# Graph layer with residual and layer norm: batch loops written out, the boundary normalisation split, and the degrees counted by a tree of adds

**Profiler page.** One profiled execution on the slowest core, in us unless ns is written; L12 is line 12 of the kernel. 1 busy time (PEld: TensorE's weight loads), 2 busy tenths in 40 slices (PEclk: granted clock), 3 DMA queues, 4 the chain that ended last, 5 costly groups with the idle time before them and its releaser, 6 DMA issues.

```text
span 1700.2 us, 22939 instructions
## 1 busy us (share of the span) xinstructions
PE 1654.6 (97%) x7220; PEld 1354.6 (80%) x7220; DVE 1165.2 (69%) x2093; ACT 830.7 (49%) x1220; POOL 437.9 (26%) x260
## 2 busy tenths in 40 slices
PE   8899999999999999999999999999999999999998
PEld 6677778888788887888878888788887888888887
DVE  7699987666676666766666666666666666676665
ACT  6555558343473335634356433663346543384341
POOL 3311116111251112511134111341114311152111
PEclk9899999999999999999999999999999999999999
DMA  5345423222232222322223222232212322233221
GB/s 179 116 170 174 166 88 118 75 75 75 70 106 81 87 69 70 106 80 75 73 72 105 75 84 71 76 99 87 75 63 87 100 75 81 69 93 99 76 68 38
DMA packets 84507, 154.99 MB, mean 91 GB/s; under 512 B 9376, under 2 KB 9632, under 8 KB 84384
## 3 DMA queue, kind: packets, MB, share of 16 engines
q1 hardware_dynamic: 65952, 119.96, 21.3%
q10 hardware_dynamic: 18432, 33.43, 6.7%
HBM read 119.80 MB, written 33.55 MB: 90 GB/s over the span
## 4 chain that ended last, share of the span: by engine, by line
PE 84%; DVE 11%; issue 4%; ACT 1%; DVEq 0%; ACTq 0%; POOL 0%; POOLq 0%
PE agg_ps L278 49%; PE cross_ps L245 12%; PE main_ps L251 11%; PE main_ps L253 11%; DVE deg_part L459 3%; DVE x_raw L441 1%; DVE stats L481 1%; DVE mj L451 1%; DVE r L479 1%; DVE x_df L444 1%; DVE r L473 1%; DVE mi L451 1%; PE main_ps L230 0%; DVE W_lo L427 0%; ACT cross L327 0%
## 5 line engine op out<-in xcount | busy, mean ns | idle before, releaser
L278 PE MATMUL agg_ps<-mj_hi,adjT 128*128 128x512 f32 x2048 | 796.8, 389 | 0.0
L278 PE MATMUL agg_ps<-mj_lo,adjT 128*128 128x512 f32 x2048 | 796.7, 389 | 0.0
L209 POOL TENSOR_TENSOR mi<-mi,bias 128x512 f32<-128x512 f32 x128 | 213.6, 1669 | 1032.4 <-DVE mi L451 1032.4
L351 ACT ACTIVATE adjT<-adjT 128x2048 fp32r<-128x2048 int8 x112 | 214.7, 1917 | 497.4 <-PE agg_ps L278 497.4
L278 PEld LDWEIGHTS agg_ps<-mj_hi,adjT 128*128 128x128 f32 x2048 | 384.6, 188 | 79.9
L278 PEld LDWEIGHTS agg_ps<-mj_lo,adjT 128*128 128x128 f32 x2048 | 384.6, 188 | 79.8
L251 PE MATMUL main_ps<-W_hi,x_hi 128*128 128x512 f32 x1016 | 399.3, 393 | 0.0
L253 PE MATMUL main_ps<-W_lo,x_lo 128*128 128x512 f32 x1016 | 398.6, 392 | 0.0
L479 DVE TENSOR_TENSOR r<-agg_ps,r 128x512 f32<-128x512 f32 x128 | 88.5, 692 | 323.7 <-PE agg_ps L278 323.2
L444 DVE SCALAR_TENSOR_TENSOR x_df<-x_raw,x_hi 128x512 fp32r<-128x512 f32 x254 | 299.7, 1180 | 8.7
L245 PE MATMUL cross_ps<-W_df,x_df 128*128 128x512 f32 x1016 | 279.7, 397 | 20.6 <-DVE x_df L444 20.2
(11 more groups left out here) (39 smaller groups left out, 590.1 us busy)
## 6 DMA issues: line engine op xcount, KB each, us to landing
x_raw<-in_xt SPq DMA_DIRECT2D x128, 256.0 KB, 2.6
r<-in_x SPq DMA_DIRECT2D x128, 256.0 KB, 2.8
out<-r SPq DMA_DIRECT2D x127, 256.0 KB, 2.0
x_raw<-in_xt ACTq DMA_DIRECT2D x126, 256.0 KB, 2.7
adj_in<-in_adjt SPq DMA_DIRECT2D x64, 256.0 KB, 4.1
r<-in_wt SPq DMA_DIRECT2D x4, 256.0 KB, 5.6
mj<-in_xt SPq DMA_DIRECT2D x2, 256.0 KB, 3.9
x_raw<-in_wt SPq DMA_DIRECT2D x2, 256.0 KB, 4.3
```

The lines of the kernel that those rows point to most:

```text
L209: pool.tensor_tensor(mi[i % 2][:, :], mi[i % 2][:, :], bias[:, :], ALU.add).then_inc(mib_ready, 1)
L278: last = nc.tensor.matmul(agg_ps[i % 2][:, :], adjT[i % 2][:, j, :], part[:, j, :], start=(j == 0 and part is mj_hi), stop=(j == NT - 1 an ...
L351: nc.scalar.activation(adjT[i % 2][:, :, :], adjT8[:, :, i * P:(i + 1) * P], ACT.Copy).then_inc(adjT_ready, 1)
```

**Starting point.**

| what | before |
|---|---|
| median of the timed runs | 1701.91 us |
| span of the profiled execution | 1700.2 us |
| TensorE busy | 1654.6 us (97%) |
| VectorE busy | 1165.2 us (69%) |
| ScalarE / GpSimd busy | 830.7 us (49%) / 437.9 us (26%) |
| TensorE busy in 40 to 100, 100 to 160 us | 50.5, 55.6 of 60 us |
| TensorE busy in 310 to 360 us | 50.0 of 50 us |
| pitch of an aggregation tile in the first batch (reduces start at 221.22 and 232.41 us) | 11.2 us |
| pitch of a projection step later (cross matmuls start at 288.28 and 291.00 us) | 2.72 us |
| TensorE waits for x_df | 20.2 us, 12 times, the longest 3.2 us |

**Task.**

```python
Wi, Wj = (W[:, :Din], W[:, Din:])
mi = jnp.einsum('bkd,od->bko', x, Wi)
mj = jnp.einsum('bkd,od->bko', x, Wj)
a = adj.astype(x.dtype)
deg = a.sum(axis=1)
out = deg[None, :, None] * (mi + b) + jnp.einsum('ij,bjo->bio', a, mj)
x = _layernorm(x + out)      # (x - mean) / sqrt(var + 1e-5), last axis
```

**Change tried.** The loop over batches becomes straight code on all engines. At the end of each batch but the last VectorE makes the statistics of tile 15 only, and its normalisation follows after the first combine and split of the next batch; ScalarE takes the next batch's first cross result ahead of that tile's square root, and widens block 1 of the adjacency after the next batch's first self projection. The reduce of 2048 elements a partition becomes a tree: two adds of 512 columns, one of 512, one of 256, one of 128; deg_part and ones become fp32r, the degree matmul has two PSUM banks, and it stands in the middle of the aggregation. GpSimd widens the first four adjacency chunks during the first projections, and ScalarE the next four in the first aggregation step. The two VectorE operations on each chunk of W's self half go to one tile each, tiles 4 to 11.

```diff
-        def over_batches(eng, batch):
-            batch(0)
-            with eng.Fori(1, NB - 1) as bt:
-                batch(bt)
-            batch(NB - 1)
...
+            for bt in range(NB):
+                batch(bt)
...
+            def widen_first(k):
+                pool.wait_ge(adj_loaded[k], 16)
+                pool.tensor_copy(adjT[0][:, 4 * k:4 * k + 4, :],
+                                 adj_in[k][:, :].rearrange("p (a d) -> p a d", a=4)).then_inc(adj_wide, 1)
...
                     if not (zero and t < NATIVE):
                         rest_of_mj(NT * bt + t, t)
+                    if zero and t in (5, 7, 9, 11):
+                        widen_first((t - 5) // 2)
...
             def degree(i):
                 pe.wait_ge(deg_part_ready, i + 1)
-                if i:
-                    pe.wait_ge(deg_ready, i)
-                nc.tensor.matmul(deg_ps[:, 0:2], deg_part[i % 2][:, :], ones[:, :],
+                if i >= 2:
+                    pe.wait_ge(deg_ready, i - 1)
+                nc.tensor.matmul(deg_ps[i % 2][:, 0:2], deg_part[i % 2][:, :], ones[:, :],
                                  start=True, stop=True).then_inc(deg_in_psum, 1)
...
                 for j in range(NT):
+                    if zero and j == NT // 2:
+                        degree(i)
...
                 for i in range(NT):
-                    if zero:
-                        degree(i)
                     project(STEPS * bt + NT + i, NT + i, zero)
                     aggregate(bt, i, zero)
...
                 def step(st, middle):
                     q = first_step + st
-                    take_cross(q, st)
+                    if zero or st:
+                        take_cross(q, st)
...
-                    if zero and t >= NT - 2 * AB:
-                        widen_chunk(t - (NT - 2 * AB))
                 for i in range(NT):
                     m = base + i
                     step(NT + i, False)
+                    if zero and i == 0:
+                        act.wait_ge(adj_wide, 4)
+                        for k in range(4):
+                            widen_chunk(4 + k)
+                    if not zero and i == 0:
+                        widen(1, 0)
                     if zero:
                         keep(i)
...
+                    elif i == NT - 2 and not final:
+                        act.wait_ge(agg_done, m + 1)
+                        widen(0, i + 1 if zero else 0)
+                        root(m)
+                    elif not final:
+                        take_cross(first_step + STEPS, STEPS)
+                        root(m)
...
             def count(i):
+                flat = adjT[i % 2][:, :, :].rearrange("p j i -> p (j i)").bitcast(fp32)
                 dve.wait_ge(adj_wide, 4 * i + 4)
+                for h in range(2):
+                    lo = 2 * h * DO
+                    if i:
+                        dve.wait_ge(deg_part_ready, i)
+                    nc.vector.tensor_tensor(tally[:, h, :], flat[:, lo:lo + DO], flat[:, lo + DO:lo + 2 * DO],
+                                            ALU.add).then_inc(tally_step, 1)
+                dve.wait_ge(tally_step, 4 * i + 2)
+                nc.vector.tensor_tensor(tally[:, 0, :], tally[:, 0, :], tally[:, 1, :],
+                                        ALU.add).then_inc(tally_step, 1)
+                dve.wait_ge(tally_step, 4 * i + 3)
+                nc.vector.tensor_tensor(tally[:, 0, 0:2 * P], tally[:, 0, 0:2 * P], tally[:, 0, 2 * P:4 * P],
+                                        ALU.add).then_inc(tally_step, 1)
+                dve.wait_ge(tally_step, 4 * i + 4)
                 if i >= 2:
                     dve.wait_ge(deg_in_psum, i - 1)
-                nc.vector.tensor_reduce(deg_part[i % 2][:, :],
-                                        adjT[i % 2][:, :, :].rearrange("p j i -> p i j").bitcast(fp32),
-                                        AX.X, ALU.add).then_inc(deg_part_ready, 1)
+                nc.vector.tensor_tensor(deg_part[i % 2][:, :], tally[:, 0, 0:P], tally[:, 0, P:2 * P],
+                                        ALU.add).then_inc(deg_part_ready, 1)
...
                     split_x(q + 2, t + 2)
-                    if zero and t in (3, 5, 7, 9):
-                        order = DK + (t - 3) // 2
-                        split_w(W_ORDER[order], order)
+                    if t == 0:
+                        normalise(base - 1, GT - 1, False)
+                    if zero and 4 <= t < 4 + 2 * DK:
+                        order = DK + (t - 4) // 2
+                        if t % 2 == 0:
+                            rest_of_w(W_ORDER[order], order)
+                        else:
+                            difference_of_w(W_ORDER[order], order)
...
                     residual(m, i, bt, zero)
-                    normalise(m, i % GT, i % 2, final and i == NT - 1)
+                    statistics(m, i % GT, i % 2)
+                    if final or i < NT - 1:
+                        normalise(m, i % GT, final and i == NT - 1)
```

More of the change, by code:

```diff
@@ L13, in bass_adj_resnorm @@
     ACT = mybir.ActivationFunctionType
-    AX = mybir.AxisListType
     NB, N, D = x.shape
@@ L60, in bass_adj_resnorm @@
         adj_in = [sb(f"adj_in{s}", [P, DO], i32) for s in range(AB)]
-        deg_part = [sb(f"deg_part{s}", [P, P], fp32) for s in range(2)]
+        deg_part = [sb(f"deg_part{s}", [P, P], fp32r) for s in range(2)]
+        tally = sb("tally", [P, 2, DO], fp32)
         bias = sb("bias", [P, DO], fp32)
         deg = sb("deg", [P, NT], fp32)
-        ones = sb("ones", [P, 2], fp32)
+        ones = sb("ones", [P, 2], fp32r)
         warm = sb("warm", [P, P], bf16)
@@ L76, in bass_adj_resnorm @@
         agg_ps = [pb(f"agg_ps{s}") for s in range(2)]
-        deg_ps = pb("deg_ps")
+        deg_ps = [pb(f"deg_ps{s}") for s in range(2)]
         w_stage = [r[0], r[1], r[2], r[3], mi[0], mi[1], x_raw[0], x_raw[1]]
@@ L105, in bass_adj_resnorm @@
         adj_kept = sem("adj_kept")
+        tally_step = sem("tally_step")
         deg_part_ready = sem("deg_part_ready")
@@ L160, in batch @@
             def batch(bt):
-                zero, final = is_first(bt), is_last(bt)
+                zero, final = bt == 0, bt == NB - 1
                 base = NT * bt
@@ L165, in batch @@
                         continue
-                    if zero and t > NT - 2 * AB and t <= NT - AB:
-                        load_chunk(AB + t - (NT - 2 * AB) - 1)
+                    if zero and t in (7, 9, 11, 13):
+                        load_chunk(AB + (t - 7) // 2)
                     q = STEPS * bt + t
@@ L191, in batch @@
                         sp.dma_start(out_tiles[m], r[i % GT][:, :]).then_inc(out_stored[i % GT], 16)
-            over_batches(sp, batch)
+            for bt in range(NB):
+                batch(bt)
             for u in range(GT):
@@ L199, in _ @@
             pool.memset(warm[:, :], 0.0).then_inc(zeroed, 1)
-            pool.memset(ones[:, :], 1.0).then_inc(zeroed, 1)
+            pool.memset(ones[:, :].bitcast(fp32), 1.0).then_inc(zeroed, 1)
             def rest_of_mj(m, t):
@@ L211, in batch @@
             def batch(bt):
-                zero = is_first(bt)
+                zero = bt == 0
                 for t in range(NT):
@@ L219, in batch @@
                     add_bias(STEPS * bt + NT + i, i)
-            over_batches(pool, batch)
+            for bt in range(NB):
+                batch(bt)
         @block.tensor
@@ L299, in _ @@
                 project_native(n)
-            over_batches(pe, batch)
+            for bt in range(NB):
+                batch(bt)
         @block.scalar
@@ L402, in batch @@
                     step(NT + i, False)
+                    if zero and i == 0:
[4 more added lines that the diff above has]
+                        widen(1, 0)
                     if zero:
                         keep(i)
-                    if not (final and i >= NT - 2):
+                    if i + 2 < NT:
                         act.wait_ge(agg_done, m + 1)
-                        if zero and i + 2 < NT:
+                        if zero:
                             for k in range(3):
@@ L412, in batch @@
                         else:
-                            widen((i + 2) % NT, i + 1 if zero else 0)
+                            widen(i + 2, 0)
                             root(m)
+                    elif i == NT - 2 and not final:
[5 more added lines that the diff above has]
+                        root(m)
                     else:
                         root(m)
-            over_batches(act, batch)
+            for bt in range(NB):
+                batch(bt)
             act.wait_ge(norm_ready, TILES + 1)
@@ L424, in _, with rest_of_w @@
         def _(dve):
-            def split_w(c, order):
+            def rest_of_w(c, order):
                 dve.wait_ge(w_hi_ready, order + 1)
@@ L428, in split_w, with difference_of_w @@
                                         ALU.subtract).then_inc(w_lo_ready, 1)
```

(21 more changed lines are left out.)

**Effect.** Faster: a run takes 2.4% less time than it did.

The changed kernel takes 1662.03 us (median of four runs, 1660.66 to 1662.43) against 1701.89 us for the kernel before; the ratio is 0.9764, 95% interval 0.9748 to 0.9781. The profiled execution spans 1660.6 us instead of 1700.2 us, and TensorE is busy for 99% of it instead of 97%.

The account below looks back on a forecast made before the run. TensorE was taken to bound all but the first batch's aggregation, where VectorE does. Gains of 21 (edges), 15 (tree), 5 (first projection), 2 (W, widening) and 1 (normalisation) sum to 44 us: 1702 - 44 = 1658 us, range 1649 to 1668.

Parts of the forecast that it names:

- The sum of 44 us: Whole kernel: forecast gains of 21 + 15 + 5 + 2 + 1 us, taking 1702 us to 1658 us.
- Straight code gives back what the back edges cost, 21 us: Five taken loop edges: TensorE idles about 2.7 us at each, four add 1.8 us of low clock; straight code recovers all.
- The fear that straight code would stall for want of instructions: Six more straight-code batches: instructions arrive late, three pauses a batch of 4.5 us add 81 us, 1739 us; slower: chance 0.02.
- The split normalisation gives 1 us or less: Batch boundary: normalisation in two parts takes tile 2's x_df off the last wait, gaining 1 us or less.
- The tree makes VectorE's tile 10.2 us and gives 15 us: First batch's aggregation: VectorE's tile falls from 11.2 to some 10.2 us, still above TensorE's 9.98; 15 x 1.0 us gained.
- The first projection isn't held, 4 us and 1 us of clock: First batch: the first reduce, 3.54 us, and its degree matmul no longer hold the first projection; 4 us plus about 1.
- W in single tiles and the widening on GpSimd, 2 us net: First projections: spread W operations and widening taken from ScalarE give some 3 us; 1 us returns through block 2's late widening.

**Why the prediction was right, and which terms were off.**

The forecast was 1658 us, the time is 1662.03 us. The sum of 44 us had the right two pillars: the loop's back edge and the pitch of the first batch's aggregation. It was 4 us too large, and all of that lies in batches 1 to 7: there 22 us were forecast and the traces show 16.7 us (19.35 us from the loop, less 2.6 us with the split normalisation). For the first batch 22 us were forecast and 22.8 us came, partly by luck, since misses on single terms offset one another.

**The main cause, in three parts.** Writing out the loop, counting the degrees with a tree of adds in place of a reduce, and taking the degree matmul away from ahead of the projection made the kernel faster. With the loop alone written out the kernel before went from 1700.8 to 1683.2 us (ratio 0.9893), and with the reduce put back in place of the tree the changed kernel went from 1662.0 to 1678.0 us. With the degree matmul alone put back ahead of the projection it took 1670.0 us.

TensorE's first cross matmul starts at a different time in each trace (the last paragraph of this section). Counted from the fifth cross matmul on, so that this drops out, the reduce costs the first batch 15.3 us and the degree matmul's old place 8.2 us. With 0.35 us from the first projections they add up to 23.9 us. Counted from the first cross matmul, the first batch got 24.1 us shorter (from 234.89 to 210.79 us); the later start took 1.3 us of it back.

**Straight code gives back what the back edges cost, 21 us.** Right in mechanism, a little large in size. In the kernel before VectorE stood 2.6 to 2.9 us at each of five taken edges, after its last operation of the batch and before its first of the next, and at the two boundaries without a taken edge it did not. Written out, the same order of work has no pause, and batches 1 to 7 got 19.35 us shorter. What remained are waits of 0.24 us at each boundary and two mid-batch waits of 0.78 us; the kernel before has one such wait too. The five batches behind a taken edge took 20.5 us more than five times 203.65 us, so the 21 us were right for the edges themselves, and the second mid-batch wait takes 1.1 us of it back. The fear that straight code would stall for want of instructions did not come true: TensorE's list of waits has nothing from batch 1 on but x_df, VectorE doesn't pause at any boundary, and the instruction queues moved fewer packets (58 and 44) than with the loop (72 and 51).

That the pause is the load of instructions is inferred, from the same sign at all ten taken edges of two traces (the kernel before, and the changed kernel with its loop put back): one packet of an instruction queue starts 0.5 to 0.9 us into the pause, and the pause ends 1.6 to 1.8 us after that packet, later where the packet is later. The Trainium skill, "Advanced Engine Details and Errata", section ISA Cache, gives engines other than TensorE 32 KB for instructions, two lines of 256 each; by that, a loop body that the two lines can't hold would be loaded again at each turn. The trace agrees in so far as VectorE, with some 260 counted instructions a batch (2093 in eight) beside its waits, pauses at the edge when such a packet moves, and that queue moves six packets of 8 KB from one edge to the next, 49 KB. Whether they are all VectorE's isn't shown, and no run here varied the length of the body.

**The split normalisation gives 1 us or less.** Wrong in sign: this is the step that failed. It put the rest of the last tile's normalisation behind the next batch's first combine and split. It was read as taking work away from ahead of the third step's x_df, and it does, but that wait is only 0.24 us in straight code. The work lands ahead of the second combine and makes the fourth x_df late: TensorE waits 0.86 us at each boundary. With the normalisation whole again, and ScalarE's order with it, six batches took 203.65 us instead of 204.27 us, batches 1 to 7 together 3.4 us less, and the profiled span was 3.2 us shorter. A part of the loss is the short operation in the second part, which took 1.06 us instead of 0.22 us, since it ended only when GpSimd's operation beside it had (434.99 and 435.01 us at one boundary). The 0.84 us that it gained in length are about the wait of 0.86 us, but no run takes them out alone. The Trainium skill, "SBUF — State Buffer", section Who interferes with whom, says that a VectorE instruction with two SBUF inputs contends with a GpSimd instruction that reads SBUF; the trace agrees, with 1.06 against 0.22 us here and 1.78 against 0.69 us for the operations on W.

The two parts of the change also overlap. With the loop put back the changed kernel took 1672.1 us, 10 us more, where the loop alone had cost the kernel before 18 us. With the split VectorE reaches the edge 1.6 us sooner, part of its pause passes while TensorE still has two steps to do, and the rest is split into two waits (1.50 and 1.04 us at one edge), which at four of the five edges were not followed by the low clock. So the split is worth having with the loop, where batches 1 to 7 took 1443.24 us with it and 1447.21 us in the kernel before, and costs time without the loop.

**The tree makes VectorE's tile 10.2 us and gives 15 us.** Right: the pitch of its adds is 10.20 us, and putting the reduce back cost 15.7 us in the first batch and 16.0 us in the time. One thing was missed: TensorE's own pitch is 10.14 us in this stage, not 9.98, as the degree matmul now stands among the aggregation's. TensorE has no wait left there, so a faster tree would bring nothing but a smaller lag at the stage's end. That lag is real: VectorE starts the last tile's sum at 224.16 us, 2.4 us after TensorE has begun the next batch, and the first boundary pays with a wait of 1.97 us and a step of 4.35 us. With the degree matmul put back ahead of the projection, VectorE starts that sum only 0.27 us after TensorE has begun the next batch, and the first boundary has the usual wait of 0.86 us and no more.

**The first projection isn't held, 4 us and 1 us of clock.** Too small. The term was taken from the length of the first reduce, 3.54 us, but in program order the reduce stands behind the last combine and split of the projections, and TensorE waited for all of it. The waits of TensorE in the kernel before (us in total, times, longest) show it:

```profile
PE deg_ps L261 <- DVE deg_part L459: 6.7, 1, 6.7
```

With the degree matmul ahead of the projection again TensorE waited 6.0 us and ran the projection at the low clock, which took 5.2 us instead of 2.7 us, and the time rose by 7.9 us.

**W in single tiles and the widening on GpSimd, 2 us net.** Almost nothing, 0.35 us. From the first cross matmul to that of the last projection with W's neighbour half the changed kernel took 43.58 us, the kernel before 43.93 us, and the changed kernel with the operations on W put back in pairs 44.41 us. So by these traces the spread gives 0.8 us, and the widening in its new place costs 0.5 us. The times, 1663.6 us with the pairs and 1662.0 us without, can't be told apart. In pairs, a step with W and the one behind it take 6.9 us together in the kernel before and 7.2 us where GpSimd's widening falls beside them, as VectorE and GpSimd hold each other up. The steps behind those with W got shorter, 2.7 to 2.9 us instead of 3.1 us. ScalarE no longer widens in them, and VectorE waits 0.6 us there ahead of each combine instead of 1.07 us for ScalarE's cross result.

What stays open: TensorE's first cross matmul came at 12.11 us in the trace of before and at 13.37 us in the one after, where TensorE had waited 0.8 us for a chunk of W. Over all kernels run it lies between 11.7 and 13.8 us, one trace each: at 11.7 and 12.1 us in the two traces without such a wait, at 12.7 to 13.8 us in the six with one. No run isolates the cause.

**What to carry to other kernels.**

Read a loop's back edge as an operation of its own. Look for idle time on each engine between its last operation of one turn and its first of the next, and compare it with a boundary that has no taken edge; written out, this kernel lost a pause of 2.6 to 2.9 us at each of five edges. Before moving work away from in front of a wait, measure that wait in the kernel that will be left: here it was 0.24 us, and the moved work made the next one 0.86 us. When an engine is made faster up to the pitch of the next one, expect a lag at the end of the stage, and look what waits for it there.

**What the hardware showed that was not expected.**

A wait of 1.97 us of TensorE, in a stretch that had been busy all the time, was followed by a step of 4.35 us instead of 2.72 us, while waits of 1.50 and 1.04 us one step apart, and one of 2.74 us at the first edge of the kernel before, were followed by no slow step: the granted clock stayed at 1.00 and the step behind them took 2.90 and 2.87 us. Waits of 1.87 and 1.04 us at another edge were followed by a fall of the clock, so the length of the wait alone doesn't tell which it will be. An operation on a single column of VectorE took 1.06 us instead of 0.22 us when it met GpSimd's 512 columns.
